# Attention's TensorE order inside a pair of heads, input rows ahead of weights in the first stage, and early gate tiles in another buffer

## What was changed

In the first stage x tiles 0 to 2 must have landed before the K weights are asked for; wk comes in four parts, one for each K group; the conversions of wq follow the landing of later x tiles. Four of the expert weights' conversions move to right behind those of wq. K is copied out by ScalarE, not VectorE, and for blocks 1 to 3 the V groups go first, each as soon as its own tile is turned. In attention the query matmul of iterations 0 to 2 is done in iteration 2 (three of them), the first half of the memory part all at once in iteration 1, the second half in iterations 7, 9, 11 and 13 (11 to 14 in router steps), the router's matmuls in 7 to 10 instead of 4 to 7, and the turning of rows in two halves in 14 and 15. The first eight gated tiles of the shared stage go through the buffer sil_a, which overlaps nothing that is still being stored, and ScalarE no longer waits for the last rows of x2 before them.

```diff
@@ -217,6 +217,7 @@
     sd0 = Region(nc, R1 + 4096)
     sdn0 = sd0.sb("sdn0", [P, SC * 512], BF16)
     sil = sd0.sb("sil", [P, 2 * 512], BF16)
+    sil_a = Region(nc, R1 + 49152 + 15 * 4096).sb("sil_a", [P, 2 * 512], BF16)
     rt = Region(nc, sd0.off)
     rt2i = Region(nc, R1 + 49152 + 21 * 4096)
     eq = rt.sb("eq", [P, NT * 8], F32)
...
@@ -287,6 +288,9 @@
     def bank8(ps):
         return ps[:, :].bitcast(BF16).rearrange("p (k s) -> p k s", k=8)
 
+    def silbuf(k):
+        return (sil_a if k < 8 else sil)[:, 512 * (k % 2):512 * (k % 2 + 1)]
+
     def hsh(c, lo, hi):
         return hA[:, S * c + lo:S * c + hi] if c < 21 else hB[:, lo:hi]
 
...
@@ -437,10 +442,10 @@
         g.wait_ge(s_pool, 1)
         g.iota(tini[:, :].rearrange("p (c w) -> p c w", w=2)[:, :, 0], pattern=[[0, NJ]], base=S,
                channel_multiplier=1).then_inc(s_io, 1)
-        g.dma_start(wk[:, :], wk_d).then_inc(s_wk, 16)
+        g.wait_ge(s_x[2], 16)
+        for i in range(4):
+            g.dma_start(wk[:, KC * P * i:KC * P * (i + 1)], wk_d[i]).then_inc(s_wk[i], 16)
         g.dma_start(wv[:, :], wv_d).then_inc(s_wv, 16)
-        for oc in range(4):
-            g.dma_start(wq_b[oc], wq_d[oc]).then_inc(s_cq[oc % 4], 16)
         m4 = memn[:, :].rearrange("p (c o) -> p c o", c=4)
         g.dma_start(m4[:, :, 0:DKV + 1], mem_d).then_inc(s_msc, 16)
         g.dma_start(rout[:, :], rout_d).then_inc(s_msc, 16)
...
@@ -452,8 +457,11 @@
                allow_small_or_imprecise_dtypes=True).then_inc(s_io, 1)
         g.iota(icon[:, :], pattern=[[P, NPC]], base=0, channel_multiplier=1,
                allow_small_or_imprecise_dtypes=True).then_inc(s_io, 1)
-        for oc in range(4, KC):
-            g.wait_ge(s_cq[oc % 4], 16 * (oc // 4))
+        for oc in range(KC):
+            if oc < 8:
+                g.wait_ge(s_x[(4 + oc) % 4], 16 * ((4 + oc) // 4 + 1))
+            if oc >= 4:
+                g.wait_ge(s_cq[oc % 4], 16 * (oc // 4))
             g.dma_start(wq_b[oc], wq_d[oc]).then_inc(s_cq[oc % 4], 16)
 
         def convert(u):
...
@@ -468,19 +476,24 @@
             g.dma_start(sgu[:, GUW * (c % 2):GUW * (c % 2 + 1)], sgu_d[c]).then_inc(s_sgu[c % 2], 16)
 
 
-        for u in range(62):
-            g.wait_ge(s_pv, NT * u + 1)
+        for i in range(4):
+            g.wait_ge(s_cq[i], 16 * 4)
+        for u in range(4):
             convert(u)
-            if u == 58:
+        for u in range(4, 4 + 62):
+            g.wait_ge(s_pv, NT * (u - 4) + 1)
+            convert(u)
+            if u == 4 + 58:
                 g.wait_ge(s_x2[2], 64)
                 load_sgu(0)
                 load_sgu(1)
-        done = 62
+        done = 66
         for c in range(2, SC):
             load_sgu(c)
             for _ in range(2 if c % 2 else 1):
-                convert(done)
-                done += 1
+                if done < UNITS:
+                    convert(done)
+                    done += 1
             if c == 6:
 
                 g.iota(tdat[:, :].rearrange("p (t k w) -> p t k w", k=2, w=2)[:, :, :, 0],
...
@@ -501,8 +514,7 @@
                 g.dma_start(sdn0[:, :], sdn_d[0]).then_inc(s_sdn[0], 16)
         g.wait_ge(s_u, len(SEQ))
         g.dma_start(sdn1[:, :], sdn_d[1]).then_inc(s_sdn[1], 16)
-        for u in range(done, UNITS):
-            convert(u)
+        assert done == UNITS
         for i in range(2):
             g.wait_ge(s_cv[i], 16 * (UNITS // 2))
         g.wait_ge(s_rt, 2)
...
@@ -598,7 +610,7 @@
                 t.wait_ge(s_kev, 4 * b + i - 1)
             for kc in range(KC):
                 ins = t.matmul(psS[:, 512 * (i % 2):512 * (i % 2 + 1)],
-                               wk[:, DKV * kc + P * i:DKV * kc + P * (i + 1)], xln(b, kc, 0, 512),
+                               wk[:, P * (KC * i + kc):P * (KC * i + kc + 1)], xln(b, kc, 0, 512),
                                start=(kc == 0), stop=(kc == KC - 1))
             ins.then_inc(s_kg, 1)
 
...
@@ -614,15 +626,22 @@
 
         for L in range(4):
             tr_first(L)
-        t.wait_ge(s_wk, 16)
-        for b in range(NB):
-            t.wait_ge(s_tev, 8 * (b + 1))
-            for i in range(8):
-                if b == 0 and i == 4:
-                    t.wait_ge(s_wv, 16)
-                (k_group if i < 4 else v_group)(b, i % 4)
-                if i % 2 == 1 and b < NB - 1:
-                    tr_first(4 * (b + 1) + i // 2)
+        t.wait_ge(s_tev, 8)
+        for i in range(4):
+            t.wait_ge(s_wk[i], 16)
+            k_group(0, i)
+        t.wait_ge(s_wv, 16)
+        for i in range(4):
+            v_group(0, i)
+        for b in range(1, NB):
+            tr_first(4 * b)
+            for i in range(4):
+                if i < 3:
+                    tr_first(4 * b + i + 1)
+                t.wait_ge(s_tev, 2 * (4 * b + i + 1))
+                v_group(b, i)
+            for i in range(4):
+                k_group(b, i)
 
         for qi in range(KC):
             t.wait_ge(s_wq[qi % 2], 16 * (qi // 2 + 1))
...
@@ -665,19 +684,32 @@
                                    skip_group_check=True)
             ins.then_inc(s_pv, 1)
 
-        def memory_part(G, half, ci):
-
-            if ci == 0:
+        def memory_part(G, half, cis):
+
+            if cis[0] == 0:
                 t.wait_ge(s_jev, JP[("am", G, half)])
                 if half == 0:
                     t.wait_ge(s_sig, 4 * (G // 4) + 4)
             qg, tok = (G % NP) // 4, G % 4
-            o = 2048 * (qg % 2) + 512 * ci + P * tok
             lo, hi = (256, 513) if half == 0 else (0, 256)
-            ins = t.matmul(psJ[:, 0:hi - lo], sig[:, o:o + P], memn[:, 514 * ci + lo:514 * ci + hi],
-                           start=(ci == 0), stop=(ci == 3))
-            if ci == 3:
+            for ci in cis:
+                o = 2048 * (qg % 2) + 512 * ci + P * tok
+                ins = t.matmul(psJ[:, 0:hi - lo], sig[:, o:o + P], memn[:, 514 * ci + lo:514 * ci + hi],
+                               start=(ci == 0), stop=(ci == 3))
+            if cis[-1] == 3:
                 ins.then_inc(s_j, 1)
+
+        def next_query(G, kcs):
+
+            qi, b = G + KC, G // NP
+            if kcs[0] == 0:
+                t.wait_ge(s_wq[qi % 2], 16 * (qi // 2 + 1))
+                t.wait_ge(s_qev, qi)
+            for kc in kcs:
+                ins = t.matmul(psQ[:, :], wqr[:, D * (qi % 2) + P * kc:D * (qi % 2) + P * (kc + 1)],
+                               xln(b + 1, kc, 0, 512), start=(kc == 0), stop=(kc == KC - 1))
+            if kcs[-1] == KC - 1:
+                ins.then_inc(s_q, 1)
 
         def router_part(T, ps_lo, first, kcs):
             for kc in kcs:
...
@@ -699,33 +731,35 @@
                     t.wait_ge(s_tev, 2 * NT)
                     t.wait_ge(s_msc, 32)
                 scores(G, tc)
+                if tc == 2 and b < NB - 1:
+                    next_query(G, (0, 1, 2))
                 if it >= 2:
                     weighted(it - 2)
-                if qi < NB * KC:
-                    if tc == 0:
-                        t.wait_ge(s_wq[qi % 2], 16 * (qi // 2 + 1))
-                        t.wait_ge(s_qev, qi)
-                    ins = t.matmul(psQ[:, :], wqr[:, D * (qi % 2) + P * tc:D * (qi % 2) + P * (tc + 1)],
-                                   xln(b + 1, tc, 0, 512), start=(tc == 0), stop=(tc == KC - 1))
-                    if tc == KC - 1:
-                        ins.then_inc(s_q, 1)
-                if tc < 4:
-                    memory_part(G, 0, tc)
-                elif tc < 8:
-                    if b >= 1 and 10 <= n <= 13:
-                        T = 4 * (b - 1) + n - 10
-                        if tc == 4:
-                            t.wait_ge(s_jev, JP[("lg", T)])
-                        ins = router_part(T, 0, True, range(4 * (tc - 4), 4 * (tc - 3)))
-                        if tc == 7:
-                            ins.then_inc(s_j, 1)
-                elif tc < 12:
-                    memory_part(G, 1, tc - 8)
-                elif b >= 1 and 1 <= n <= 8 and tc == 13:
+                if tc > 2 and b < NB - 1:
+                    next_query(G, (tc,))
+                if tc == 1:
+                    memory_part(G, 0, (0, 1, 2, 3))
+                if with_logits and 7 <= tc <= 10:
+                    T = 4 * (b - 1) + n - 10
+                    if tc == 7:
+                        t.wait_ge(s_jev, JP[("lg", T)])
+                    ins = router_part(T, 0, True, range(4 * (tc - 7), 4 * (tc - 6)))
+                    if tc == 10:
+                        ins.then_inc(s_j, 1)
+                if with_logits and 11 <= tc <= 14:
+                    memory_part(G, 1, (tc - 11,))
+                if not with_logits and tc in (7, 9, 11, 13):
+                    memory_part(G, 1, ((tc - 7) // 2,))
+                if with_turn and tc >= 14:
                     T, h = 4 * (b - 1) + (n - 1) // 2, (n - 1) % 2
-                    t.wait_ge(s_ln, NT + T + 1)
```

(97 more changed lines are left out.)

## What the kernel has to compute

```python
x = x + attn(layernorm(x), Wq, Wk, Wv, memory, memory_norm, memory_weight)
x = x + ffn(layernorm(x), router_w, gate_w, up_w, down_w, shared weights)

# attn, per sequence: S = 2048, D = 2048, 4 query groups x 8 heads x 64
q, k, v = x @ Wq.T, x @ Wk.T, x @ Wv.T            # q: S x 2048, k and v: S x 512
probs = softmax(q_h @ k_h.T / 8)                  # 32 query heads share 8 key heads
a_dot = probs @ v_h
sigma = elu(q)                                    # by group of 512 columns
a_mem = sigma @ memory / (sigma @ memory_norm)
out = a_dot * (1 - w) + a_mem * w

# ffn: softmax router over 8 experts of width 1408, top 2 renormalised,
# plus a shared expert of width 2816; all silu(x @ g) * (x @ u) @ d
```

## Baseline

| what | before |
|---|---|
| time, median of 3 runs | 3738.2 us (3735.71 to 3940.21) |
| profiled execution | 3737.62 us |
| span of its slowest core, cores' range | 3736.0 us, 3666.5 to 3736.0 us |
| PE, ACT, DVE, POOL busy | 3324.0, 1243.3, 938.0, 670.3 us |
| 0 to 60 us: PE busy, granted clock, DMA share | 1.87 us, 1.00, 0.95 |
| 60 to 120 us | 25.73 us, 0.88, 1.05 |
| 120 to 180 us | 36.17 us, 0.75, 0.57 |
| 180 to 240 us | 41.17 us, 0.85, 0.20 |
| 240 to 300 us | 57.60 us, 0.95, 0.05 |
| 900 to 1000 us (attention): PE busy, ACT busy, clock | 93.25, 92.55 us, 1.00 |
| 1000 to 1100 us (with router steps) | 91.09, 86.47 us, 0.97 |
| 1200 to 1300 us (last block) | 83.62, 99.15 us, 1.00 |
| TensorE waiting for normalised rows (xlr) in 0 to 310 us | 129.2 us in 11 waits, longest 44.5 us |
| TensorE waiting to write router sums into psJ, 1240 to 1480 us | 6.9 us in 4 waits |

### Profiler output for the unedited kernel

How to read it: one execution, slowest core, us unless ns; L and a number is a source line. 1 busy time by engine, 2 the same in 40 slices (tenths; PEclk the granted TensorE clock), 3 DMA queues, 4 the chain that set the end, 5 groups by cost and what they waited for, 6 DMA issues and landing times.

```text
span 3736.0 us, 66102 instructions; the slowest of 8 cores (3666.5 to 3736.0 us)
## 1 busy us (share of the span) xinstructions
PE 3324.0 (89%) x25043; PEld 1721.5 (46%) x25043; DVE 938.0 (25%) x2226; ACT 1243.3 (33%) x1528; POOL 670.3 (18%) x732
## 2 busy tenths in 40 slices
PE   1588999999989886979999888999999999999998
PEld 1243444444444443434444333446555556555565
DVE  2231334433433533201111022221111112111111
ACT  1121999889989995100010000001001011010010
POOL 0000000000000000030000000024444444444442
PEclk9789999999999998989999989999999999999999
DMA  9614687896986772658988695455584673654722
GB/s 171 122 46 144 119 148 142 154 167 126 163 161 115 147 120 93 94 73 118 139 119 117 101 188 163 155 186 143 145 237 109 180 235 95 191 168 112 232 52 52
DMA packets 130719, 517.93 MB, mean 139 GB/s; under 512 B 64624, under 2 KB 65136, under 8 KB 96880
## 3 DMA queue, kind: packets, MB, share of 16 engines
q0 software_dynamic: 92544, 386.18, 53.1%
q1 hardware_dynamic: 37872, 127.52, 11.8%
HBM read 1152.52 MB, written 230.24 MB: 370 GB/s over the span
## 4 chain that ended last, share of the span: by engine, by line
PE 67%; DMA 14%; ACT 9%; issue 4%; DVE 4%; another core or an unknown queue 1%; ACTq 0%; POOL 0%; DVEq 0%; SPq 0%; POOLq 0%
PE psS L834 16%; PE psS L747 15%; PE psV L845 9%; ACT pb L937 7%; DMA ew<-ew_b,gidx 7%; PE psV L791 7%; PE psS L645 5%; PE psV L660 5%; PE psQ L708 3%; DMA xb<-x 2%; DMA x2s<-x_r 2%; PE psS L609 1%; PE psS L600 1%; PE psV L632 1%; DMA ew_b<-ew 1%
## 5 line engine op out<-in xcount | busy, mean ns | idle before, releaser
L937 ACT ACTIVATE pb<-psS 128x1024 bf16<-128x1024 f32 x1024 | 976.3, 1043 | 145.9 <-PE psS L645 140.5
L834 PE MATMUL psS<-ew,xgT 128*128 128x352 bf16 x4992 | 766.8, 313 | 12.1 <-DMA ew<-ew_b,gidx 10.6
L747 PE MATMUL psS<-xlnT,sgu_sb 128*128 128x512 bf16 x2816 | 618.5, 382 | 43.3 <-issue 22.4
L834 PEld LDWEIGHTS psS<-ew,xgT 128*128 128x128 bf16 x4992 | 485.4, 98 | 268.7 <-issue 14.7
L519 POOL DMA_INDIRECT ew<-ew_b,gidx x468 | 465.0, 994 | 734.9 <-PE psS L834 302.9
L660 PE MATMUL psV<-va,pb 128*128 128x65 bf16 x8192 | 442.1, 195 | 16.6 <-issue 4.3
L747 PEld LDWEIGHTS psS<-xlnT,sgu_sb 128*128 128x128 bf16 x2816 | 276.4, 98 | 383.0 <-issue 57.0
L645 PE MATMUL psS<-qT,kT 64*128 64x512 bf16 x2048 | 406.8, 390 | 47.9 <-ACT pb L937 38.4
L660 PEld LDWEIGHTS psV<-va,pb 128*128 128x128 bf16 x8192 | 313.6, 98 | 262.8 <-issue 253.7
L968 ACT ACTIVATE sl<-psS 128x352 bf16<-128x352 f32 x156 | 72.3, 463 | 1085.2 <-PE psS L834 716.3
L845 PE MATMUL psV<-ew,hT 128*128 128x512 bf16 x1716 | 395.5, 382 | 38.1 <-DMA ew<-ew_b,gidx 37.7
(11 more groups left out here) (140 smaller groups left out, 1787.4 us busy)
## 6 DMA issues: line engine op xcount, KB each, us to landing
ew_b<-ew POOLq DMA_DIRECT2D x96, 1408.0 KB, 15.8
xb<-x SPq DMA_DIRECT2D x32, 1024.0 KB, 10.4
wqr<-wq_b SPq DMA_DIRECT2D x64, 512.0 KB, 5.5
sgu_sb<-sgu POOLq DMA_DIRECT2D x22, 1024.0 KB, 11.6
x_r<-xb SPq DMA_DIRECT2D x16, 1024.0 KB, 12.3
x2s<-x_r SPq DMA_DIRECT2D x64, 256.0 KB, 4.0
out<-osb SPq DMA_DIRECT2D x64, 256.0 KB, 3.9
sdn<-sdn POOLq DMA_DIRECT2D x4, 2816.0 KB, 27.4
```

The lines of the kernel that those rows point to most:

```text
L747: ins = t.matmul(ps, sgu[:, o:o + P], xln((tb + 1) % 4, kc, 0, 512), start=(kc == 0), stop=(kc == KC - 1))
L834: ins = t.matmul(psS[:, o:o + GC], xgT(j)[:, P * kc:P * (kc + 1)], w[:, GC * kc:GC * (kc + 1)], start=(kc == 0), stop=(kc == KC - 1))
L937: own.mark(s.activation(pb[:, 1024 * (it % 3):1024 * (it % 3 + 1)], psS[:, 1024 * (it % 2):1024 * (it % 2 + 1)], AF.Exp, scale=SCALE), s_ex)
```

## Forecast, written ahead of the run

The prediction took x tiles, not TensorE, to pace the first stage, reloads the query groups, and ScalarE and TensorE to be nearly level in attention; 95 - 6 + 35 + 8 = 132 us, 3738 - 132 = 3606 us, range 3565 to 3655 us.

## On the chip

The edit saved 3.8% of the run time.

The changed kernel takes 3597.84 us (median; 3591.44 us at the lowest) where the one before took 3738.2 us. The ratio is 0.9622, with a 95% interval of 0.959 to 0.9654, which is about 140 us. One of the four new runs (3954.35 us) and two of the four of the kernel before (3940.21 and 4050.99 us) were disturbed on a die and are left out of the ratio.

A forecast was written before the change was run, and what follows sets the result against it.

The forecast's parts named there:

- The first stage: First stage: with x first and wq held behind it, K and V end at about 190 us instead of 289, gaining 95 us.
- one V group, four K groups and the turning: End of first stage: this work follows the last tile, after transfers busy until about 170 us, ending at about 190 us.
- because they share the DMA engines: First stage: x tiles land late through sharing DMA engines with wk, wv, wq; TensorE waits 129.2 us for normalised rows.
- the first tile takes 37.00 us: First stage, kernel before: the first x tile was read as taking 37.00 us to land, a later one 49.08 us.
- The query groups: Query groups: still bound by reloads, now sharing the DMA engines with four expert conversions; 6 us added.
- Attention: Attention: twelve router steps at about 1.5 to 2.5 us, with the ordinary ones, give 35 us.
- the router steps: Attention: moving the router to iteration 7 should find psJ free, saving about 1.5 to 2.5 us in each of twelve steps.
- The ordinary steps: Attention: ScalarE and TensorE nearly level, so spreading fillers gives only some 0.3 us in each of 48 steps.
- The start of the shared stage: Start of shared stage: without the first gated tile's wait for an 8.11 us store, the chain goes on about 8 us earlier.

## Afterwards

### Why the total was about right and its terms were not

**The main cause.** The change made the kernel about 140 us faster. Of it 66 us come from the first stage with the query groups behind it: attention starts at 280.8 us instead of 346.6 us (sums of the stages' medians). The main cause there is that x tiles no longer hold each other up. Before, VectorE kept a landed tile, and its buffer, until the next one had landed, while the loads came late and K and V were made in an order that stood still meanwhile. The new order on the compute engines and x ahead of the weights each take away most of that loss alone: undoing one costs at most 12 us, undoing both costs 47.9 us of the 66 us. Behind that are 38 us of attention, 32 us of the shared down stage and 13 us of the shared gate and up stage, less 7 us in the experts' stage, which differs by 23 us between kernels that don't touch it. The forecast of 3606 us was 8 us above the measured 3597.84 us, and that was luck: a term that was 19 us too large and a gain of 32 us that was missing worked against each other, and smaller misses did the rest.

**The first stage: size off, and its reason only half right.** The prediction held that x tiles came late because they shared the DMA engines with the weights, that asking for x first would cure it, and that K and V would end at about 190 us, 95 us sooner. They end at 208.1 us, 76.3 us sooner. Two steps failed. The first is the end of the stage, "one V group, four K groups and the turning" behind transfers that are busy until about 170 us, 20 us in all. The last tile of x landed at 176.9 us and K and V ended 31 us later (medians of the cores). On the slowest core these were 5.4 us for the tile's statistics and normalising on VectorE, which the sum left out, 1.9 us of turning, 7.5 us for two V groups and 13.8 us for the four K groups. That the transfers went on beyond 170 us, with a DMA share of 0.68 from 180 to 240 us, was the smaller part: with the four expert conversions put back at the end the share there is 0.24 and the last tile landed at 168.0 us, and K and V still ended at 203.2 us. They ended at 203.0 us in another kernel, too, that has the changed one's first stage untouched.

The second is the reason, "because they share the DMA engines". Before, the last tile of x had landed at 202.9 us, and K and V ended 81 us later, so late loads were not all that held them. With the loads back in their old order and all else changed, attention starts at 280.5 us, the same as with x first; with the compute engines back in theirs, at 289.9 us; with both back, at 328.7 us. Before, VectorE took the statistics of the next tile before it normalised the one it had, so a tile already there waited, with its buffer, for one that was late (the second tile, begun at 40.08 us, was normalised at 64.81 us, after the third had landed). Either remedy takes away most of that loss: loads that come on time, or not waiting for them. With both orders old, normalising at once alone made attention start 23.9 us sooner, and the order of TensorE and ScalarE (V groups first, K copied by ScalarE) another 24.3 us. Of the 66 us, 18 us remain that none of these edits took back; the K weights in four parts are the likeliest cause, and that is argued and not shown. The prediction also read "the first tile takes 37.00 us": that was the second of four asked for at once, and the first had landed at 23.4 us.

The Trainium skill, DMA: Bandwidth & Descriptors, section "Queues, rings and completion order", says that each DMA engine goes round robin between the queues it has work for, a packet at a time. The trace agrees: with the loads in their old order the tiles of x and the pieces of the K weights, which come by two queues, land in pairs (at 13.4 and 13.3 us, 20.1 and 19.9 us, 26.3 and 26.1 us), and a tile of x took 12.49 us ahead of the weights and 48.06 us beside the conversions of the query weights.

**The query groups: right direction, size low.** Forecast 6 us more, measured 10.5 us more (62.2 to 72.7 us). With the four expert conversions at the end again it was 61.5 us; with x no longer ahead of the weights, 60.4 us. Either relief is enough. The early expert conversions land until about 228 us; when K and V end at 208 us, the first reloads run beside them (10.38 us for the first that is waited for), and when K and V end at 220 us, the conversions are done.

**Attention: about right.** Forecast 35 us, measured 38.1 us. For the router steps the prediction said that TensorE waits 2.14 us for psJ and then runs at the lower clock, and that this is worth 1.5 to 2.5 us a step. The twelve router steps of a core went from 225.1 to 202.6 us together, 1.9 us each (medians of the cores), and with only the router's matmuls put back in iterations 4 to 7 they took 222.7 us, with a wait of 2.25 us and scores at 0.61 us again. The ordinary steps were put at 0.3 us each, and all 52 steps without the router went from 879.1 to 861.8 us, 0.3 us each; in the other kernels with this order they took 853.2 to 860.2 us. No run took their causes apart. In the traces the query matmuls no longer wait for the copy of the last query tile (13.9 us in all before), and ScalarE is busy for 97.97 of the 100 us from 300 us on, where the kernel before had 94.90 of the 100 us from 400 us on.

**The start of the shared stage: size off.** The prediction took the 8.11 us of a store out of the chain ahead of the first gated tile. Forecast 8 us, measured 13.0 us over the gate and up stage, read from the traces, since no run undid this edit alone: TensorE can go on to the third gate tile as soon as the first is gated, 23.3 us after the last scores begin instead of 38.9 us, while before it stood for 15.3 us behind ScalarE, which waited for a store.

**The shared down stage: missed.** The prediction said nothing of it, and counted the four moved conversions only as a cost. They stood behind the second load of the shared down weights, just where the stage's first residual rows are loaded, and TensorE waited 38.1 us there for output tiles. Moved away, the stage takes 318.6 us instead of 350.6 us; with only those conversions put back it takes 350.2 us. This 32 us is what made up for the first stage. Their early place costs 13 to 16 us at attention's start, so that the move is worth some 15 to 19 us in all. With the move alone undone the whole time was 3599.03 us, beside 3597.84 us: a gain of this size is less than the 23 us by which the experts' stage differs from run to run.

### What to carry to other kernels

When a loop takes a look at the next tile before it finishes the present one, it ties the present tile's result and buffer to the landing of the next; finish the tile first wherever loads may be late. Such a look ahead, taken out alone, was worth 24 us here. When two changes cure the same loss, undo each alone and both together before giving the gain to either. And price work that is moved away at both ends: look at what waited beside it in its old place, not only at what it will disturb in the new one.

### What the runs showed of the hardware

- In the changed kernel a tile of x of 1 MB, the third of four asked for at once, took 12.49 us ahead of the weights. The next four, beside the conversions of the K and V weights, took 14 to 18 us each, and one asked for at 112.40 us, beside those of the query weights, took 48.06 us. The DMA share was 0.84 from 0 to 20 us and 0.96 from 112 to 160 us. With the loads in their old order a later tile took 48.61 us. Asking for x first helps only the tiles that are really ahead.
- When a tile landed went with the size of the transfer beside it on the other queue. With the K weights in one piece (2 MB in bfloat16), they and the first tile of x landed at 23.2 and 23.4 us, and the V weights and the second tile at 39.7 and 39.9 us. With the K weights in four pieces and all else in the old order, the pieces landed at 13.3, 19.9, 26.1 and 32.0 us and the tiles at 13.4, 20.1, 26.3 and 32.2 us (one core each).
- After a wait of 2.2 us TensorE's scores ran at 0.61 us at once in one step, and at 0.39 us for two iterations and then at 0.61 us in the next. The slow scores can follow such a wait late. All the same the router's early place cost 1.7 us a step, less than the wait itself. The Trainium skill, TensorE: Matmul & The Clock Gate, section "HAM oscillation — how this bites in real kernels", tells of waits for DMA that put the array back to half rate again and again; the trace agrees in that each of the two waits of 2.2 us was followed by slow scores.
- The routed experts' stage, the same code in all eight kernels, took 1215.7 to 1238.8 us as a median of the cores, from run to run. That is as much as most single terms here, and stage times read from the trace were what could tell them apart.
